# GpSimd's weight splits in four pieces, placed behind each norm's tiles, in a six-stage decoder kernel

## The chip, the cores and the metric

One Trainium2 chip, 8 NeuronCores. Each core computes one of the 8 sequences on its own; all run the same program and exchange nothing. A core has five engines: TensorE (PE: matrix products, results to PSUM banks), VectorE (DVE), ScalarE (ACT), GpSimd (POOL) and SyncE (SP, here the queue that issues the DMAs). The metric is the device time in microseconds of the slowest core; lower is better.

## The reference

Six residual sublayers on x of shape (8, 256, 512), all float32:

```python
def reference(x, ctx, ...):
    x = x + attention(layernorm(x), causal=True, heads=16)      # L0_attn, with biases
    x = x + feature_attention(layernorm(x), ctx)                # softmax over q^T k / sqrt(512), axis 1; times ctx
    x = x + ffn(layernorm(x))                                   # fp8 operands, gelu(x wg0) * (x wg1), then w_linear
    x = x + attention(layernorm(x), causal=False, heads=16)     # L1_attn
    x = x + head_cross_attention(layernorm(x), ctx)             # 8 heads, over blocks of 32 rows
    x = x + moe(layernorm(x))                                   # 8 experts, top 2, plus a shared expert
    return x
```

`layernorm` subtracts the row mean and divides by the square root of variance plus 1e-5. In the last sublayer softmax(x gate_w^T) gives the two experts of a row and their factors, and each expert is silu(x w1^T) * (x w2^T) w3^T with a hidden width of 352.

## The kernel before

**Numbers.** Most products are done in bf16 with float32 split into an upper and a lower half: ScalarE rounds a value to bf16 (upper), another engine subtracts that from the original (lower), and TensorE sums three products. A *split* is that subtraction. For weights it is `tensor_tensor(lower, whole, upper, subtract)` in `convert_pool` (L464, on GpSimd) or `convert_vector` (L453, on VectorE), after `convert_scalar` (L442) has written the upper half. The MLP's weights are only cast to fp8 (L444 on ScalarE, L456 on VectorE).

**Weights.** 30 loads pass through three staging slots in order; each load comes in two halves (`part` 0 and 1) of 1024 columns for attention weights and 1536 for the others. Loads 0 to 3 are attention 0, 4 to 11 the MLP, 12 to 15 attention 1, and 16 to 29 groups of the experts (two hidden tiles each). `load_sync` runs on SP's queue in order and waits before load n until load n - 3 has been converted. Item `L170` in a table is load 17, half 0. Expert loads go round four buffers: 16 and 17 to the two halves of `freg`, 18 and 19 to those of `wreg`, 20 and 21 to `freg` again.

**Order.** Each engine works through its own table in `PLANS`, stage by stage, strictly in order; engines meet only at semaphores. TensorE, ScalarE and VectorE have one table per stage, GpSimd one for the whole program. The letters that matter here: `N` a norm, `T` a tile turned for TensorE and split, `H` twelve dummy products that keep TensorE busy (L611), `L` a conversion, `S` on VectorE the row maxima of a head pair (L892, L893, L896, then L902 and L905, which write the negated maximum in two halves), `Q` the division by the softmax sums (L914 reciprocal), `B` exponentials, `R` row copies of the maxima, `C` split of finished heads, `c`/`C` on ScalarE/GpSimd in stage attention 0 the context's two tiles (L981, L987), `w` the gate weights' split (L1598, L1600), and on GpSimd `S` the selection matrix for the experts (`selection_pool`: a clearing to 1 and two selections on 2816 columns, L567 to L572) and `B` the output bias added to x.

**A norm.** Six of them, numbered 0 to 5 (attention 0, feature, MLP, attention 1, head, experts). Per tile of 128 rows VectorE adds the last stage's output, takes statistics (L585 to L589), GpSimd raises the variance to the power -1/2 (`norm_pool`, L599), and VectorE writes y (L592, 512 columns, SBUF to SBUF), tile 0 then tile 1. In the expert stage the gate split stands between y and the turned tiles in VectorE's queue. GpSimd has, directly behind norm 2 the selection matrix, behind norm 3 splits of attention weights and a group, and behind norm 5 four halves of groups 17 and 18; the selection matrix lies where the context was and waits for both context splits. The lower halves of load 19 are split by VectorE at the end of the head stage; the upper halves of load 17 are cast by ScalarE in the head stage.

## Time and profile before

| | us |
|---|---|
| median of 3 runs | 375.51 |
| lowest, highest | 375.35, 376.54 |
| the profiled execution, its own time | 377.21 |
| its span, slowest core (core 4) | 374.5 |
| spans of all cores | 368.7 to 374.5 |

Busy shares of the span: PE 86%, PE weight loads 57%, DVE 65%, ACT 51%, POOL 24%. The stages of core 4 begin about here: attention 0 at 0, feature at 74, MLP at 93, attention 1 at 130, head at 194, experts at 241 us. A timeline row names the start, the duration, the engine, the line, output and inputs with sizes, and in brackets how long the engine stood idle before it and on whom. An instruction that has been issued but cannot proceed counts as busy.

### The profile page before, as it was taken

To read this page: it belongs to the slowest core of one execution; us is meant where nothing else is said; L and a number is where in the kernel's file an instruction comes from. 1 tells how busy PE (TensorE), PEld (TensorE's weight loads), DVE (VectorE), ACT (ScalarE), POOL (GpSimd) and SP (SyncE) were. 2 spreads that over 40 slices of the span, in tenths; PEclk is the share of its full clock that TensorE was granted. 3 is DMA by queue.
4 is the path that set the end of the run, shared out by engine and by line. 5 is a ranking of instruction groups with operands and counts; after the bars stand their busy time and mean duration, and the time that the engine had idled before them with its cause. 6 is when DMAs were issued, how large, how long until landed. Compare 5 with 4: busy or idle time off the path is not lost.

```text
span 374.5 us, 6661 instructions; the slowest of 8 cores (368.7 to 374.5 us)
## 1 busy us (share of the span) xinstructions
PE 320.7 (86%) x2664; PEld 214.6 (57%) x2680; DVE 243.4 (65%) x436; ACT 191.0 (51%) x292; POOL 88.1 (24%) x74
## 2 busy tenths in 40 slices
PE   2098898879696959999899898937999999999996
PEld 2067566453584546766455222435967767876783
DVE  3157779867569664758658989593248496663563
ACT  1554677749157651445727877320445727535330
POOL 6492001017910089100000000094000000016500
PEclk9999999999899887999999999985999999999999
DMA  6989899786500009500000000026503655870001
GB/s 139 310 226 303 263 309 348 234 227 236 193 0 2 1 5 315 195 2 2 3 0 2 0 3 0 2 84 186 238 0 109 209 147 212 262 246 0 2 0 56
DMA packets 10846, 47.46 MB, mean 127 GB/s; under 512 B 1584, under 2 KB 1584, under 8 KB 10816
## 3 DMA queue, kind: packets, MB, share of 16 engines
q1 hardware_dynamic: 10816, 47.04, 39.6%
q8 instruction: 21, 0.34, 0.4%
q14 instruction: 9, 0.07, 0.1%
HBM read 45.64 MB, written 0.52 MB: 123 GB/s over the span
## 4 chain that ended last, share of the span: by engine, by line
PE 62%; DVE 18%; DMA 9%; ACT 7%; issue 2%; POOL 1%; SPq 1%; ACTq 0%; DVEq 0%
PE bank L1526 20%; PE bank L1539 9%; DMA sb_stage<-attn_w 6%; PE bank L697 4%; PE bank L1324 4%; PE bank L671 4%; DMA sb_stage<-mlp_w 3%; PE bank L775 3%; DVE sb_y L592 2%; PE bank L1136 2%; PE bank L788 2%; PE bank L611 2%; PE bank L1319 2%; PE bank L1124 2%; DVE sb_rowmax L1400 1%
## 5 line engine op out<-in xcount | busy, mean ns | idle before, releaser
L464 POOL TENSOR_TENSOR sb_wreg<-sb_stage,sb_wreg 128x1024 bf16<-128x1024 f32 (+1 forms) x16 | 38.1, 2395 | 95.4 <-ACT sb_wreg L442 95.4
L1526 PE MATMUL bank<-sb_yhi_reg,sb_freg 128*128 128x256 bf16 x256 | 47.3, 282 | 6.6 <-DVE sb_ylo_reg L1604 6.6
L442 ACT CAST sb_wreg<-sb_stage 128x1024 bf16<-128x1024 f32 (+1 forms) x28 | 33.4, 1230 | 22.4 <-DMA sb_stage<-attn_w 13.2
L599 POOL TENSOR_TENSOR sb_rstd<-sb_var,sb_neghalf 128x1 f32<-128x1 f32 x12 | 8.2, 679 | 131.5 <-DVE sb_var L589 131.4
L1526 PE MATMUL bank<-sb_ylo_reg,sb_freg 128*128 128x256 bf16 x128 | 36.1, 282 | 0.0
L697 PE MATMUL bank<-sb_yhi_reg,sb_wreg 128*128 128x256 bf16 x128 | 26.9, 304 | 9.7 <-DVE sb_ylo_reg L867 9.6
L1526 PE MATMUL bank<-sb_yhi_reg,sb_wreg 128*128 128x256 bf16 x192 | 33.8, 273 | 0.0
L1526 PEld LDWEIGHTS bank<-sb_yhi_reg,sb_freg 128*128 128x128 bf16 x256 | 25.9, 101 | 11.1 <-DVE sb_ylo_reg L1604 6.8
L1574 ACT ACTIVATE sb_work<-bank 128x256 f32<-128x256 f32 x28 | 10.6, 381 | 31.3 <-PE bank L1526 31.3
L1526 PE MATMUL bank<-sb_ylo_reg,sb_wreg 128*128 128x256 bf16 x96 | 26.2, 273 | 0.0
L611 PEld LDWEIGHTS bank<-sb_ident 128*128 128x128 bf16 x384 | 23.1, 101 | 2.2 <-issue 1.4
L611 PE MATMUL bank<-sb_ident 128*128 128x128 bf16 x384 | 24.0, 225 | 0.0
L442 ACT CAST sb_freg<-sb_stage 128x1536 bf16<-128x1536 f32 x16 | 23.0, 1470 | 0.2 <-PE bank L1539 0.2
L671 PE MATMUL bank<-sb_split,sb_place 128*96 128x256 bf16 x128 | 19.0, 277 | 4.8 <-DVE sb_split L872 3.3
L453 DVE TENSOR_TENSOR sb_freg<-sb_stage,sb_freg 128x1536 bf16<-128x1536 f32 x10 | 17.5, 1754 | 8.6 <-ACT sb_freg L442 8.6
L1580 ACT CAST sb_work<-sb_work 128x256 bf16<-128x256 f32 x28 | 11.1, 403 | 23.1 <-DVE sb_work L1663 20.1
L697 PEld LDWEIGHTS bank<-sb_yhi_reg,sb_wreg 128*128 128x128 bf16 x128 | 14.0, 109 | 13.6 <-DVE sb_ylo_reg L867 8.9
L1539 PE MATMUL bank<-sb_freg,sb_work 128*128 128x512 bf16 x92 | 20.8, 379 | 0.2
L1400 DVE TENSOR_REDUCE sb_rowmax<-bank 128x1 f32<-128x512 f32 x32 | 19.9, 682 | 1.5 <-PE bank L1297 1.4
L1663 DVE TENSOR_TENSOR sb_work<-sb_work,bank 128x256 f32<-128x256 f32 x28 | 11.7, 420 | 13.7 <-PE bank L1526 13.2
L1526 PEld LDWEIGHTS bank<-sb_yhi_reg,sb_wreg 128*128 128x128 bf16 x192 | 18.8, 98 | 3.0
L1667 DVE TENSOR_TENSOR sb_work<-sb_work 128x256 bf16<-128x256 f32 x28 | 14.9, 553 | 7.5 <-ACT sb_work L1580 7.3
(186 smaller groups left out, 723.8 us busy)
## 6 DMA issues: line engine op xcount, KB each, us to landing
sb_stage<-moe_w SPq DMA_DIRECT2D x28, 768.0 KB, 6.3
sb_stage<-mlp_w SPq DMA_DIRECT2D x16, 768.0 KB, 11.7
sb_stage<-attn_w SPq DMA_DIRECT2D x16, 512.0 KB, 8.7
sb_x<-x SPq DMA_DIRECT2D x2, 256.0 KB, 3.1
sb_bias_v<-attn_bv SPq DMA_DIRECT2D x1, 512.0 KB, 12.4
sb_bias_o<-attn_bo SPq DMA_DIRECT2D x1, 512.0 KB, 13.6
sb_selreg<-ctx SPq DMA_DIRECT2D x1, 512.0 KB, 14.1
sb_ct<-ctx_t SPq DMA_DIRECT2D x1, 512.0 KB, 9.8
```

The lines of the kernel that those rows point to most:

```text
L442: nc.scalar.copy(there[0], whole).then_inc(s.hi[n], 1)
L453: nc.vector.tensor_tensor(there[1], whole, there[0], ALU.subtract).then_inc(s.lo[n % SLOTS][part], 1)
L464: nc.gpsimd.tensor_tensor(there[1], whole, there[0], ALU.subtract).then_inc(s.lo[n % SLOTS][part], 1)
L611: nc.tensor.matmul(bank[:, 0:P], m.ident16[:, :], m.ident16[:, :], start=True, stop=True)
L671: ins = nc.tensor.matmul(out, stat, mov, start=(n == 0), stop=(n == len(terms) - 1))
L697: ins = nc.tensor.matmul(bank[:, 0:S], stat, mov, start=(c == 0 and n == 0), stop=(c == KC - 1 and n == 2))
L1324: ins = nc.tensor.matmul(dst[32 * r:32 * r + 32, :], stat(r), h.prob[:, k, r, :], start=(k == 0), stop=(k == KC - 1))
L1400: nc.vector.tensor_reduce(m.rowmax[:, half, at:at + 1], h.A[n % 3][:, :], AX.X, ALU.max).then_inc(s.ha_free, 1)
L1526: ins = nc.tensor.matmul(bank[t % 2][:, 0:S], w[which][:, c, :], y[:, c, :], start=(c == 0 and k == 0), stop=(c == KC - 1 and k == 2))
L1539: ins = nc.tensor.matmul(x.O[i][:, :], hid[t % 4][:, rows], w3[w], start=(t == 0 and k == 0), stop=(t == TILES - 1 and k == 2))
L1663: nc.vector.tensor_tensor(x.hid[t % 4], scaled, x.H2[b][:, 0:S], ALU.mult).then_inc(s.hid_ready, 1)
L1667: nc.vector.tensor_tensor(x.h_lo[t % 4], x.hid[t % 4], x.h_hi[t % 4], ALU.subtract).then_inc(s.hid_lo, 1)
```

## The change

GpSimd's splits are cut into four instructions over a quarter of the columns each, of which the last signals. GpSimd's table gets a new item `y` (norms 1, 3, 4, 5): a wait for the tiles of that norm to be written (norm 3, 5) or split (1, 4). The selection matrix `S` moves from behind norm 2 to before norm 1, and ScalarE's second context cast `c1`, on which it depends, from late in attention 0 to behind `Z020`. The gate split `w` moves from VectorE's expert table to attention 0, with a buffer of its own. The splits of loads 17 and 18 move from behind norm 5 to behind norm 4; those of load 19 go from VectorE to GpSimd in the same place; the upper halves of load 17 go from ScalarE's head table to attention 1. The small query and key biases get a semaphore of their own.

```diff
@@ attn0
         "ACT": """
-L000 L010 L011 T0 T1 L020 L001 L021 P10 P00 P11 P01 Z000 L030 L031 c0 Z101 Z110 Z111 P12 P02 R00 Z020 L041 P03
+L000 L010 L011 T0 T1 L020 L001 L021 P10 P00 P11 P01 Z000 L030 L031 c0 Z101 Z110 Z111 P12 P02 R00 Z020 c1 L041 P03
...
         "DVE": """
...
-S20 V0 L070 L061 L071 Q0 S21 P13 C0 Q1 S30 S31 L081 Q2 C1 C2 Q3 C3 L091
+S20 V0 L070 L061 L071 w Q0 S21 P13 C0 Q1 S30 S31 L081 Q2 C1 C2 Q3 C3 L091
@@ program
-I M N0 L010 L011 K L020 L021 B0 C0 C1 N1 L120 L121 L130 L131 N2 S N3 L140 L141 L150 L151 L160 L161 B1 N4 N5 L170
-L180 L171 L181 G L270 L271 L280 L281
+I M N0 L010 L011 K L020 L021 B0 C0 C1 S N1 y1 L120 L121 L130 L131 N2 N3 y3 L140 L141 L150 L151 L160 L161 B1 N4 y4
+L170 L171 L180 L181 L190 L191 N5 y5 G L270 L271 L280 L281
@@ convert_pool
-    nc.gpsimd.tensor_tensor(there[1], whole, there[0], ALU.subtract).then_inc(s.lo[n % SLOTS][part], 1)
+    w = whole.shape[-1] // POOL_PIECES
+    for k in range(POOL_PIECES):
+        cols = slice(k * w, (k + 1) * w)
+        ins = nc.gpsimd.tensor_tensor(there[1][:, cols], whole[:, cols], there[0][:, cols], ALU.subtract)
+    ins.then_inc(s.lo[n % SLOTS][part], 1)
@@
+def norm_done_pool(pool, nc, m, s, norm):
+
+    if norm == NORM["head"]:
+        pool.wait_ge(s.hy_lo, NT)
+    elif norm == NORM["feature"]:
+        pool.wait_ge(s.fy_lo, NT)
+    else:
+        pool.wait_ge(*y_tile_ready(s, norm, NT - 1))
@@ load_sync
-    sp.dma_start(m.bias_qk[:, :, :], dram["attn_bqk"]).then_inc(s.bias_in, 16)
+    sp.dma_start(m.bias_qk[:, :, :], dram["attn_bqk"]).then_inc(s.bias_qk_in, 16)
@@ attention_scalar
-            act.wait_ge(s.bias_in, 48)
+            act.wait_ge(s.bias_qk_in, 16)
```

GpSimd from the context's second split to the splits behind norm 3; `sb_c_lo` is the context's lower part, `sb_selreg` the selection matrix, `sb_rstd` a norm's 1/sigma, two tiles each. Before:

```order
L987 TENSOR_TENSOR sb_c_lo<-sb_selreg,sb_c_hi 128x512 x2
L599 TENSOR_TENSOR sb_rstd<-sb_var,sb_neghalf 128x1 x2
L464 TENSOR_TENSOR sb_wreg<-sb_stage,sb_wreg 128x1024 x4
L599 TENSOR_TENSOR sb_rstd<-sb_var,sb_neghalf 128x1 x2
L567 MEMSET sb_selreg 128x2816
L569 AFFINE_SELECT sb_selreg<-sb_selreg 128x2816
L572 AFFINE_SELECT sb_selreg<-sb_selreg 128x2816
L599 TENSOR_TENSOR sb_rstd<-sb_var,sb_neghalf 128x1 x2
L464 TENSOR_TENSOR sb_wreg<-sb_stage,sb_wreg 128x1024 x4
```

and now:

```order
L1006 TENSOR_TENSOR sb_c_lo<-sb_selreg,sb_c_hi 128x512 x2
L574 MEMSET sb_selreg 128x2816
L576 AFFINE_SELECT sb_selreg<-sb_selreg 128x2816
L579 AFFINE_SELECT sb_selreg<-sb_selreg 128x2816
L606 TENSOR_TENSOR sb_rstd<-sb_var,sb_neghalf 128x1 x2
L470 TENSOR_TENSOR sb_wreg<-sb_stage,sb_wreg 128x256 x16
L606 TENSOR_TENSOR sb_rstd<-sb_var,sb_neghalf 128x1 x4
L470 TENSOR_TENSOR sb_wreg<-sb_stage,sb_wreg 128x256 x16
```

The selection matrix has left the place behind norm 2's two `sb_rstd` rows and stands behind `sb_c_lo`; each 1024-column split is four of 256.

GpSimd from the bias added in attention 1 to the expert stage. Before:

```order
L952 TENSOR_TENSOR sb_x<-sb_x,sb_bias_o 128x512 x2
L599 TENSOR_TENSOR sb_rstd<-sb_var,sb_neghalf 128x1 x4
L464 TENSOR_TENSOR sb_freg<-sb_stage,sb_freg 128x1536
L464 TENSOR_TENSOR sb_wreg<-sb_stage,sb_wreg 128x1536
L464 TENSOR_TENSOR sb_freg<-sb_stage,sb_freg 128x1536
L464 TENSOR_TENSOR sb_wreg<-sb_stage,sb_wreg 128x1536
L1685 MEMSET sb_work 128x256
```

and now:

```order
L971 TENSOR_TENSOR sb_x<-sb_x,sb_bias_o 128x512 x2
L606 TENSOR_TENSOR sb_rstd<-sb_var,sb_neghalf 128x1 x2
L470 TENSOR_TENSOR sb_freg<-sb_stage,sb_freg 128x384 x8
L470 TENSOR_TENSOR sb_wreg<-sb_stage,sb_wreg 128x384 x16
L606 TENSOR_TENSOR sb_rstd<-sb_var,sb_neghalf 128x1 x2
L1706 MEMSET sb_work 128x256
```

24 pieces now stand between norm 4 and norm 5, eight of them for load 19, and none between norm 5 and the last buffer clearing.

ScalarE at the end of attention 1; `sb_heads_hi` is item `C`, the copies to `sb_qreg` are `R`, the rows into `sb_work` exponentials. Before:

```order
L837 ACTIVATE sb_work<-bank 128x512 x3
L843 CAST sb_heads_hi<-sb_work 128x256
L828 COPY sb_qreg<-bank 2x2x256 x2
L837 ACTIVATE sb_work<-bank 128x512 x4
L843 CAST sb_heads_hi<-sb_work 128x256 x2
L442 CAST sb_wreg<-sb_stage 128x1536 x2
L1357 CAST sb_yhi_reg<-sb_y 128x512 x2
```

and now:

```order
L854 ACTIVATE sb_work<-bank 128x512 x3
L860 CAST sb_heads_hi<-sb_work 128x256
L445 CAST sb_freg<-sb_stage 128x1536
L845 COPY sb_qreg<-bank 2x2x256 x2
L854 ACTIVATE sb_work<-bank 128x512 x2
L445 CAST sb_freg<-sb_stage 128x1536
L854 ACTIVATE sb_work<-bank 128x512 x2
L860 CAST sb_heads_hi<-sb_work 128x256 x2
L445 CAST sb_wreg<-sb_stage 128x1536 x2
L1376 CAST sb_yhi_reg<-sb_y 128x512 x2
```

The two casts to `sb_freg`, load 17, stand before the row copies and in the middle of the four exponentials.

## Rows read from the trace of the kernel before

**Rows 1.** Page: TensorE clock in 40 slices of 9.4 us; chain by engine
```profile
PEclk9999999999899887999999999985999999999999
...
PE 62%; DVE 18%; DMA 9%; ACT 7%; issue 2%; POOL 1%; SPq 1%; ACTq 0%; DVEq 0%
```

**Rows 2.** VectorE timeline, last norm: start us, us, engine, line, operation, tiles
```profile
243.88 0.54 DVE L592 TENSOR_SCALAR sb_y<-sb_x,sb_mv,sb_rstd 128x512 f32<-128x512 f32 x1
244.86 3.31 DVE L592 TENSOR_SCALAR sb_y<-sb_x,sb_mv,sb_rstd 128x512 f32<-128x512 f32 x1 [0.44 <-POOL sb_rstd L599]
248.09 3.06 DVE L1598 CAST sb_work<-sb_gate_w 128x32 bf16<-128x32 f32 x1
251.19 3.02 DVE L1600 TENSOR_TENSOR sb_work<-sb_gate_w,sb_work 128x32 bf16<-128x32 f32 x1
```

**Rows 3.** Timeline of GpSimd, the same stretch: the third of four splits
```profile
251.08 3.08 POOL L464 TENSOR_TENSOR sb_freg<-sb_stage,sb_freg 128x1536 bf16<-128x1536 f32 x1
```

**Rows 4.** TensorE timeline before the expert stage, then at the third norm
```profile
241.20 4.86 PE L611 MATMUL bank<-sb_ident 128*128 128x128 bf16 x84
...
255.47 0.39 PE L1526 MATMUL bank<-sb_yhi_reg,sb_freg 128*128 128x256 bf16 x1 [6.58 <-DVE sb_ylo_reg L1604]
...
138.79 0.37 PE L697 MATMUL bank<-sb_yhi_reg,sb_wreg 128*128 128x256 bf16 x1 [0.93 <-DVE sb_ylo_reg L867]
```

**Rows 5.** Windows: busy us (instructions) by engine, TensorE clock, DMA share, GB/s
```profile
250.00:251.00 1.00, 0.00 (x0) 0.00 (x0) 1.00 (x1) 0.81 (x1) 1.00 (x1) 0.69 0.90 375
...
260.00:261.00 1.00, 1.00 (x8) 0.78 (x7) 0.13 (x1) 0.00 (x0) 0.00 (x0) 0.69 0.92 248
...
255.00:260.00 5.00, 4.53 (x22) 3.23 (x23) 0.41 (x1) 0.38 (x1) 2.47 (x2) 0.50 0.78 213
...
76.00:82.00 6.00, 3.93 (x47) 2.91 (x46) 3.93 (x9) 3.47 (x4) 1.34 (x2) 1.00 0.74 203
```

**Rows 6.** Timelines of VectorE and of GpSimd at the second and third norm
```profile
96.95 2.63 DVE L592 TENSOR_SCALAR sb_y<-sb_x,sb_mv,sb_rstd 128x512 f32<-128x512 f32 x1 [0.45 <-POOL sb_rstd L599]
...
134.08 2.33 DVE L592 TENSOR_SCALAR sb_y<-sb_x,sb_mv,sb_rstd 128x512 f32<-128x512 f32 x1 [0.44 <-POOL sb_rstd L599]
...
86.86 8.50 POOL L464 TENSOR_TENSOR sb_wreg<-sb_stage,sb_wreg 128x1024 bf16<-128x1024 f32 x4 [8.25 <-ACT sb_wreg L442]
...
96.86 2.44 POOL L567 MEMSET sb_selreg<- 128x2816 bf16 x1
```

**Rows 7.** Timeline of VectorE, the scalings that end the feature stage
```profile
86.54 0.35 DVE L1059 TENSOR_SCALAR sb_work<-sb_ct,sb_small 128x256 f32<-128x256 f32 x1
...
89.31 1.97 DVE L1059 TENSOR_SCALAR sb_work<-sb_ct,sb_small 128x256 f32<-128x256 f32 x1
```

**Rows 8.** GpSimd and VectorE timelines: context split, selection matrix, attention 0
```profile
63.80 1.16 POOL L987 TENSOR_TENSOR sb_c_lo<-sb_selreg,sb_c_hi 128x512 bf16<-128x512 f32 x1 [31.28 <-ACT sb_c_hi L981]
...
102.03 2.53 POOL L572 TENSOR_SCALAR_AFFINE_SELECT sb_selreg<-sb_selreg 128x2816 bf16<-128x2816 bf16 x1
...
40.78 0.96 DVE L456 CAST sb_freg<-sb_stage 128x1536 fp8e4<-128x1536 f32 x1 [1.86 <-DMA sb_stage<-mlp_w]
...
53.66 0.96 DVE L456 CAST sb_freg<-sb_stage 128x1536 fp8e4<-128x1536 f32 x1 [0.95 <-DMA sb_stage<-mlp_w]
...
64.05 0.93 DVE L902 TENSOR_SCALAR sb_negmax<-sb_rowmax 128x4 bf16<-128x4 f32 x1
```

**Rows 9.** Windows: one stretch of attention 0, columns as above
```profile
54.00:60.00 6.00, 5.11 (x69) 3.60 (x67) 5.90 (x12) 3.29 (x8) 0.00 (x0) 1.00 1.00 330
```

**Rows 10.** Timeline of ScalarE at the end of attention 1
```profile
181.61 0.58 ACT L828 COPY sb_qreg<-bank 2x512 bf16<-2x512 bf16 x1 [0.31 <-PE bank L741]
...
183.35 2.30 ACT L837 ACTIVATE sb_work<-bank 128x512 f32<-128x512 f32 x4
```

**Rows 11.** Timelines of VectorE and of TensorE, head stage, first half of the maxima
```profile
205.99 0.17 DVE L1406 TENSOR_SCALAR sb_negmax<-sb_rowmax 128x8 bf16<-128x8 f32 x1
...
206.42 0.61 PE L1306 MATMUL bank<-sb_ident,sb_negmax 128*2 128x128 bf16 x8
```

More of the change, by code:

```diff
@@ L60 @@
 RING = 4
+POOL_PIECES = 4
 NORM = {"attn0": 0, "feature": 1, "mlp": 2, "attn1": 3, "head": 4, "experts": 5}
@@ L290, in __init__ @@
         self.bias_in = sem("bias_in")
+        self.bias_qk_in = sem("bias_qk_in")
         self.context_in = sem("context_in")
@@ L877, in fill @@
             v.wait_ge(s.f_full, f.full)
+            if layer == 0:
+                v.wait_ge(s.bias_in, 32)
             nc.vector.tensor_tensor(a.vals[:, at[0], :], bank[:, :], m.bias_v[:, layer, :], ALU.add)\
@@ L924, in add_before @@
         add_feed_forward(v, nc, m, s, i)
-    steps = {"N": lambda: norm_vector(v, nc, m, s, a.norm, add_before), "S": maxima, "Q": normalise, "C": lower_heads}
+    steps = {"N": lambda: norm_vector(v, nc, m, s, a.norm, add_before), "S": maxima, "Q": normalise, "C": lower_heads, "w": lambda: gate_weights_vector(v, nc, m, s)}
     for item in order(a.name, "DVE"):
@@ L948, in bias_pool @@
     if layer == 0:
-        pool.wait_ge(s.bias_in, 48)
+        pool.wait_ge(s.bias_in, 32)
     pool.wait_ge(*y_tile_ready(s, norm, NT - 1))
@@ L1463, in __init__ @@
         self.row = work[:, 3600:3600 + 4 * NT].rearrange("p (k i) -> p k i", k=4)
-        self.gw16 = work[:, 3616:3616 + KC * E].bitcast(BF16).rearrange("p (w c e) -> p w c e", w=2, c=KC)
+        self.gw16 = m.gw16[:, :, :, :]
         self.comb_t = work[:, 4096:4096 + S // 2].bitcast(BF16)
@@ L1587, in expert_scalar, with gate_weights_vector @@
             steps[item[0]](*whole_number(item))
+def gate_weights_vector(v, nc, m, s):
+    v.wait_ge(s.gate_w_in, 16)
+    nc.vector.tensor_copy(m.gw16[:, 0], m.gate_w[:, :, :]).then_inc(s.gw_parts, 1)
+    v.wait_ge(s.gw_parts, 1)
+    nc.vector.tensor_tensor(m.gw16[:, 1], m.gate_w[:, :, :], m.gw16[:, 0], ALU.subtract).then_inc(s.gw_parts, 1)
 def expert_vector(v, nc, m, s):
@@ L1672, in add_output @@
             nc.vector.tensor_tensor(m.x[:, i, :], m.x[:, i, :], x.O[i][:, :], ALU.add).then_inc(s.x_done, 1)
-    steps = {"N": lambda: norm_vector(v, nc, m, s, x.norm, add_before), "w": gate_weights, "T": turned, "g": gate_step,
+    steps = {"N": lambda: norm_vector(v, nc, m, s, x.norm, add_before), "T": turned, "g": gate_step,
              "m": hidden, "l": lower_hidden, "A": add_output}
```

18 lines of the change are left out of this document (7 added, 11 removed).

## The prediction

> **What bounds the kernel now.** I read the chain of work that ended last first [rows 1]: 62% of the span is TensorE, 18% VectorE, 9% DMA. In the expert stage the chain is TensorE without a break, so nothing else there is worth anything; time can only be won in front of it, where a norm stands between two stages and TensorE has nothing to do but wait. The timeline of VectorE over the last norm shows why that wait is long [rows 2]. Writing y for tile 0 takes 0.54 us; the same instruction for tile 1 takes 3.31. The two instructions that split the gate weights, on 32 columns, take 3.06 and 3.02. GpSimd meanwhile runs four splits of 1536 columns, each some 3.1 us; one of them begins at 251.08 [rows 3], in the very moment in which VectorE's cast ends (251.15), and VectorE's next instruction then lasts until 254.21, when that split is over. So a VectorE instruction with its data in SBUF stands until the GpSimd instruction in progress is finished, and gets in at its end. The second and third norms show it too [rows 6]: y of tile 1 takes 2.63 us under the clearing of the selection matrix (2.44 us) and 2.33 us under a split of 1024 columns. TensorE's idle time also costs clock: it was granted less than full in the window from 250 us on, half (1.2 of 2.4 GHz) until 260, and full within the microsecond after [rows 5].
>
> The profiled execution has a span of 374.5 us and took 377.2; it lies 1.7 above the median of 375.5. The sum below is a difference within it, and I take it off the median.
>
> **The last norm.** In the changed order GpSimd is done with the three expert groups long before, and the gate split is gone. y of tile 1 then ends 0.55 after 244.86, at 245.4. From there to the first product took, at the third norm, from 136.41 (end of y) to 138.79, 2.4 us, with one transpose, one ScalarE copy and one VectorE difference [rows 4, 6]. Here the dummy products that keep TensorE busy end only at 246.06, so the transpose of tile 0 comes after them and the tile 1 one behind it, 0.6 more: 248.4 against 255.47 [rows 4]. **-7.1.** What is late next is that TensorE queue itself. The clock: it fell more than 4 us after the dummy products' end; with products again at 248.4 the gap has only some 2 us, like the 2 us idle in the window 76 to 82, which kept a clock of 1.00 [rows 5]. Between 255.5 and 260.7 half the work was lost: **-2.6**, bounds 0 and -2.6.
>
> **The second and third norm.** At the third, GpSimd now waits for y before its splits: tile 1 ends at 134.6 and not 136.4, and with tile 0 no longer in one queue with it, products start 2.1 us earlier (1.8 to 2.1). At the second, the selection matrix is gone from behind the norm (2.63 - 0.55 = 2.1 us), and the last VectorE scaling in the feature stage, 1.97 us against 0.35 [rows 7], waits at most for a quarter of a split: 1.2 less. But GpSimd must first finish four halves of attention weights, 8.50 us from 86.86 [rows 6], before it may compute the tiles' 1/sigma. It ends at 95.4, just in time for them; as sixteen pieces it ends later, and part of VectorE's gain is not taken up. A piece's own cost is not in this trace. The 512 columns of a context split take 1.16 us [rows 8], a split of 1024 takes 2.12 (8.50/4): 0.96 for 512 columns and 0.2 us for the instruction, of which some may overlap with the next. Ends: 0 and 0.2 a piece, 0 and 2.4 us for twelve further instructions; I take 0.12, 1.4 us, nearer the upper row, as back-to-back splits overlap a little. So the second norm's tile 1 is done 1.5 us earlier (1.1 to 2.6). Together **-3.6.**
> [...]
> Both gaps become shorter, and both were followed by a dip of the clock, the digits 8, 8, 8, 7 in slices 10 and 13 to 15 [rows 1]. Not falling at all would give up to 3.6 us; 4 us of half-idle TensorE remain in each, so I take a third: **-1.3**.
>
> **What is given back, attention 0.** The selection matrix now follows the second context split, whose ScalarE copy is moved from 63.1 to just behind a copy that ends near 38.1. GpSimd then splits until 40.1, clears 2816 columns (2.44 us) and runs two selections (2.59 and 2.53): busy until about 48. In the old place these hid in the MLP's products. Here VectorE works 5 to 6 us in 6 [rows 9]. Its cast of an MLP half at 40.78 [rows 8] comes into the clearing and is over at 43.2, not 41.7. The negated row maxima also stand under GpSimd: 0.93 us at 64.05, under a context split, where the like in the head stage takes 0.17 [rows 8, 11]. Behind the cast the next such pair meets the first selection (until 45.6) and its second half the other (48.1): in the old order it was done at 43.2, so VectorE is 5 us late. It stood for DMA 0.6 and 0.95 us before the casts at 50.9 and 53.66, and that takes up some: 3.7 us reach the reciprocal at 54.5. If its second instruction slips in between the two selections, 2.0. From there VectorE is full [rows 9] and the delay goes through to the end. The two gate instructions are now in this queue, 0.35; 0.76 comes back at 64.05. **+3.0**, bounds +1.3 and +4.6. TensorE queues behind VectorE there for its placements, and SP's queue behind the same casts for free staging slots; the next loads lie 7 us ahead of their use. The separate semaphore for the small bias frees ScalarE at 22.0 from two large ones, but its queue then stands for the landing of a weight half at 29.7 anyway: 0, at best -0.3.
> Where the row shows contention with one input (y, the casts), the Trainium skill (SBUF — State Buffer, Who interferes with whom) adds: two SBUF inputs contend only with a GpSimd instruction that reads. By that rule the second maxima instruction is free under the clearing, but not under the selections, where I place it.
>
> **Given back, attention 1.** Both casts of group 17 (1.47 us each) stand in ScalarE's last exponentials [rows 10]. The first begins at 181.3 in 0.3 us of idle time and pushes the two row copies by 0.6; the second stands in full between exponentials that ran back to back from 183.35. The products behind them ended last. **+2.0** (1.0 to 2.6). In the head stage they leave, but the chain there is TensorE: 0.
>
> **Given back, head.** 24 pieces of 384 columns run from 200.0, some 0.86 us each, until 221. Row maxima from PSUM I take as free. The negation at 205.99 and its partner behind it, on which TensorE waits at 206.42 [rows 11], each meet a piece: 0.4 and 0.8 us. The same at 211.8; later ones have slack. **+1.5** (0.3 to 2.4). No difference of VectorE is left there, its 3.4 us for group 19 were not in the chain.
>
> **Sum.** -7.1 - 2.6 - 3.6 - 1.3 + 3.0 + 2.0 + 1.5 = -8.1, so 375.5 - 8.1 = **367.4 us**. A difference of 0.3% (1.1 us) is about what a measurement of this kernel tells from none.
>
> **Rivals.**
> *Attention 0 gives back more.* VectorE's delay starves the DMA stream of slots and TensorE, waiting, loses clock there. Price: the upper bound, 4.6, and half of a 5 us gap, 2.5: 4.1 above the forecast, 371.5. For: VectorE is full. Against: the slots are released early. Chance 0.17.
> *Everything hides.* The second maxima instruction slips in, pieces cost nothing, clock returns at both middle norms: -1.7 - 1.1 - 1.5 = 363.1. Chance 0.13.
> *Slower: pieces do not open the port.* GpSimd's pieces carry no wait, so the next may have taken the port before VectorE gets it, and a VectorE instruction stands for a whole half, 3.3 us. It decides in the head stage, from the first negation: two instructions, 1.6 and 3.2 on average, at two points on the chain and 3.3 at a third, less the 1.5 in the sum, 11.4; plus 1.2 lost in the feature stage: 380.0. Against: at 251.08 a VectorE instruction had just got in between two splits with nothing between them. Chance 0.06.
> *It doesn't do what it says.* The pieces' overhead and the moves eat the gain, or y is long for another cause: 375.5. The equality of the durations in three places speaks against it. Chance 0.03.
> *Forecast*, 0.61, own range 364.0 to 370.5.
>
> The range: leaving out the last two rivals and the tails of the first two, **362.0 to 373.0**. Faster 0.91, within 0.3% 0.03, slower 0.06.
>
> **What would show it.** y of tile 1 near 0.55 us at every norm, and no idle TensorE over 3 us between the last dummy products and the experts' first; the clock at 1.00 there. In attention 0 the cast behind the second-group load and the maxima pair at 1 to 3 us, and the reciprocals 2 to 4 us later. ScalarE casts of 1.47 us amid the exponentials before the head stage. Negations of 0.3 to 0.9 us in the head. Wrong would be: pieces of over 1 us, VectorE rows of 3 us in the head, or the start of the head stage later than now by more than the norms give.

## The result, and the profile after

| | us |
|---|---|
| kernel before, median (4 runs beside the changed one) | 376.02 |
| changed kernel, median of 4 (lowest, highest) | 390.3 (388.45, 391.2) |
| ratio, 95% interval | 1.037 (1.033 to 1.041) |
| span of the slowest core of the profiled run (core 6) | 385.1 |

It is 14 us slower; the forecast was 8 us faster. Times here and below are medians of fast runs: some executions of any of these kernels are some per cent slower, at a lower granted clock, and are left out. The page of the changed kernel, its span, TensorE's clock in 40 slices and the chain by engine (before: [rows 1]):

```profile
span 385.1 us, 6754 instructions; the slowest of 8 cores (383.3 to 385.1 us)
PEclk9999999999898999699989868989999999999999
PE 63%; DVE 17%; DMA 6%; ACT 5%; POOL 5%; issue 2%; SPq 1%; ACTq 0%; POOLq 0%; DVEq 0%
```

The last norm did what was wanted. VectorE's timeline there (start us, us, engine, line, operation), against 3.31, 3.06 and 3.02 us in [rows 2]:

```profile
263.92 0.54 DVE L599 TENSOR_SCALAR sb_y<-sb_x,sb_mv,sb_rstd 128x512 f32<-128x512 f32 x1
264.90 0.55 DVE L599 TENSOR_SCALAR sb_y<-sb_x,sb_mv,sb_rstd 128x512 f32<-128x512 f32 x1 [0.44 <-POOL sb_rstd L606]
```

The loss stands in two rows of VectorE, one in attention 1 and one in the head. Each is a negation of a few row maxima, which takes 0.17 us elsewhere [rows 11]:

```profile
148.06 7.79 DVE L921 TENSOR_SCALAR sb_negmax<-sb_rowmax 128x4 bf16<-128x4 f32 x1
...
214.13 0.26 DVE L1425 TENSOR_SCALAR sb_negmax<-sb_rowmax 128x8 bf16<-128x8 f32 x1
214.43 0.83 DVE L1428 SCALAR_TENSOR_TENSOR sb_negmax<-sb_rowmax,sb_negmax 128x8 bf16<-128x8 f32 x1
...
221.62 7.53 DVE L1425 TENSOR_SCALAR sb_negmax<-sb_rowmax 128x8 bf16<-128x8 f32 x1
```

GpSimd's timeline over the same stretches. A row with x16 is sixteen pieces without a gap:

```profile
136.36 10.07 POOL L470 TENSOR_TENSOR sb_wreg<-sb_stage,sb_wreg 128x256 bf16<-128x256 f32 x16 [0.66 <-DVE sb_y L599]
146.39 6.99 POOL L470 TENSOR_TENSOR sb_freg<-sb_stage,sb_freg 128x384 bf16<-128x384 f32 x8
153.34 2.48 POOL L971 TENSOR_TENSOR sb_x<-sb_x,sb_bias_o 128x512 f32<-128x512 f32 x2
...
208.22 7.00 POOL L470 TENSOR_TENSOR sb_freg<-sb_stage,sb_freg 128x384 bf16<-128x384 f32 x8 [2.04 <-DVE sb_ylo_reg L1410]
215.18 13.93 POOL L470 TENSOR_TENSOR sb_wreg<-sb_stage,sb_wreg 128x384 bf16<-128x384 f32 x16
```

The first stall ends at 155.85, GpSimd's queue at 155.82 (153.34 + 2.48). The second ends at 229.15, the queue at 229.11. So VectorE did not stand for a piece (0.87 us) and not for a half (3.5 us), but for all that GpSimd had left to do, across the ends of halves and across the first of the two bias additions. The two requests at 214.13 and 214.43 in the same queue did get in at the next piece's end. All eight cores show it: 7.78 or 7.79 us in attention 1, 7.48 to 8.49 in the head. In the chain of work that ended last both stand in full, with nothing beside them:

```profile
148.06 7.80 DVE sb_negmax L921
156.10 0.59 PE bank L758 x4
...
221.62 7.54 DVE sb_negmax L1425
229.41 1.01 PE bank L1325 x8
```

TensorE runs dry in both and loses clock. Windows, with the columns of [rows 5]: at 152 to 156 and 224 to 228 it does nothing and is granted half, 1.2 GHz, and it is still at half in the next window, in which it works again:

```profile
148.00:152.00 4.00, 1.98 (x19) 1.53 (x16) 3.96 (x2) 0.95 (x2) 4.00 (x6) 1.00 0.97 308
152.00:156.00 4.00, 0.00 (x0) 0.00 (x0) 3.96 (x3) 0.00 (x0) 3.82 (x4) 0.52 1.00 257
156.00:160.00 4.00, 3.68 (x16) 2.45 (x18) 3.05 (x8) 1.18 (x2) 0.00 (x0) 0.50 0.95 304
...
224.00:228.00 4.00, 0.00 (x0) 0.00 (x0) 4.00 (x1) 0.00 (x0) 4.00 (x5) 0.50 0.68 235
228.00:232.00 4.00, 2.59 (x12) 1.25 (x13) 3.52 (x6) 1.16 (x2) 1.11 (x2) 0.50 0.74 253
```

For stage by stage I take as marks the starts of the first y of each norm in VectorE's timeline, each the median of eight cores, and the median span. A column is the time from mark to mark: the stages of the table "until" that norm. The experiments below stand in the same table.

| us | attention 0 | feature | MLP | attention 1 | head | experts |
|---|---|---|---|---|---|---|
| before | 77.4 | 18.6 | 37.2 | 61.4 | 47.2 | 130.4 |
| changed | 80.0 | 20.0 | 34.6 | 70.1 | 58.4 | 121.3 |
| e1 one piece | 79.1 | 18.4 | 34.1 | 64.5 | 56.0 | 121.3 |
| e2 before, cut | 77.6 | 20.0 | 37.2 | 66.2 | 46.8 | 122.9 |
| e3 piece waits | 79.8 | 21.4 | 35.6 | 61.8 | 48.3 | 121.3 |
| e7 cut where asked | 76.2 | 18.4 | 33.8 | 61.6 | 49.0 | 121.3 |
| e8 casts in head | 76.1 | 18.4 | 33.7 | 57.8 | 52.4 | 121.2 |
| e10 two pieces | 81.7 | 18.9 | 34.3 | 62.9 | 52.4 | 121.5 |
| e17 before, cut, waits | 78.7 | 21.4 | 37.2 | 58.1 | 47.4 | 121.3 |
| e18 fastest | 76.3 | 18.4 | 33.6 | 57.9 | 48.7 | 121.3 |

Changed less before: +2.6, +1.4, -2.6, +8.7, +11.2, -9.1, together +12.2 of span. Programs that are the same in a stage differ there by up to 1.1 us in attention 0 (80.0 in the changed kernel, 78.9 in e4; 79.1 in e1, 79.9 in e13) and by up to 0.6 elsewhere; smaller differences are not read.

### The profile page after: what moved, and what is told of

Its sections match the earlier page's. It is cut to its first block, busy times and chain, and to the rows that moved or that the text cites. A ratio compares the mean times of both kernels' runs of the same rounds, so it can differ in the third digit from the quotient of the medians.

```text
span 385.1 us, 6754 instructions; the slowest of 8 cores (383.3 to 385.1 us)
## 1 busy us (share of the span) xinstructions
PE 324.7 (84%) x2680; PEld 215.0 (56%) x2680; DVE 244.2 (63%) x434; ACT 191.5 (50%) x292; POOL 107.5 (28%) x148
## 4 chain that ended last, share of the span: by engine, by line
PE 63%; DVE 17%; DMA 6%; ACT 5%; POOL 5%; issue 2%; SPq 1%; ACTq 0%; POOLq 0%; DVEq 0%
PE bank L1545 19%; PE bank L1558 9%; PE bank L714 5%; PE bank L688 5%; POOL sb_wreg L470 4%; PE bank L1343 4%; DMA sb_stage<-mlp_w 3%; PE bank L628 3%; DMA sb_stage<-attn_w 3%; PE bank L792 2%; PE bank L1338 2%; DVE sb_negmax L921 2%; DVE sb_negmax L1425 2%; PE bank L805 2%; DVE sb_rowmax L1419 2%
## 5 line engine op out<-in xcount | busy, mean ns | idle before, releaser
L470 POOL TENSOR_TENSOR sb_wreg<-sb_stage,sb_wreg 128x256 bf16<-128x256 f32 (+1 forms) x72 | 53.5, 777 | 96.2 <-ACT sb_wreg L445 95.6
L1545 PE MATMUL bank<-sb_yhi_reg,sb_freg 128*128 128x256 bf16 x256 | 44.9, 273 | 1.6 <-DVE sb_ylo_reg L1625 1.6
L1545 PE MATMUL bank<-sb_ylo_reg,sb_freg 128*128 128x256 bf16 x128 | 34.9, 273 | 0.0
L714 PE MATMUL bank<-sb_yhi_reg,sb_wreg 128*128 128x256 bf16 x128 | 25.6, 294 | 9.8 <-DVE sb_ylo_reg L884 7.9
L1545 PE MATMUL bank<-sb_yhi_reg,sb_wreg 128*128 128x256 bf16 x192 | 33.8, 273 | 0.0
L1545 PEld LDWEIGHTS bank<-sb_yhi_reg,sb_freg 128*128 128x128 bf16 x256 | 25.0, 98 | 5.2 <-DVE sb_ylo_reg L1625 1.8
L470 POOL TENSOR_TENSOR sb_freg<-sb_stage,sb_freg 128x384 bf16<-128x384 f32 x24 | 21.4, 924 | 3.6 <-DVE sb_ylo_reg L1410 2.0
L1599 ACT CAST sb_work<-sb_work 128x256 bf16<-128x256 f32 x28 | 11.1, 402 | 21.7 <-DVE sb_work L1684 18.7
L1558 PE MATMUL bank<-sb_freg,sb_work 128*128 128x512 bf16 x96 | 21.7, 379 | 0.0
L1393 ACT ACTIVATE sb_work<-bank 128x512 f32<-128x512 f32 x32 | 17.6, 595 | 7.9 <-PE bank L1338 7.0
L714 PEld LDWEIGHTS bank<-sb_yhi_reg,sb_wreg 128*128 128x128 bf16 x128 | 13.4, 105 | 13.3 <-DVE sb_ylo_reg L884 7.2
L854 ACT ACTIVATE sb_work<-bank 128x512 f32<-128x512 f32 (+1 forms) x32 | 16.4, 543 | 8.4 <-PE bank L772 5.4
```

Of the source, the lines that this page charges most:

```text
L470: ins = nc.gpsimd.tensor_tensor(there[1][:, cols], whole[:, cols], there[0][:, cols], ALU.subtract)
L714: ins = nc.tensor.matmul(bank[:, 0:S], stat, mov, start=(c == 0 and n == 0), stop=(c == KC - 1 and n == 2))
L854: nc.scalar.activation(a.prob[:, g % 2, k, 2 * pair:2 * pair + 2, q0:S], a.B[k][:, :].rearrange("p (j n) -> p j n", j=2)[:, :, q0:S], ACT.Exp,
L1393: nc.scalar.activation(h.prob[:, k, r, :], h.B[i % 2][:, :], ACT.Exp, scale=h.scale).then_inc(s.h_exp, 1)
L1545: ins = nc.tensor.matmul(bank[t % 2][:, 0:S], w[which][:, c, :], y[:, c, :], start=(c == 0 and k == 0), stop=(c == KC - 1 and k == 2))
L1558: ins = nc.tensor.matmul(x.O[i][:, :], hid[t % 4][:, rows], w3[w], start=(t == 0 and k == 0), stop=(t == TILES - 1 and k == 2))
```

## The experiments

**The theory**: GpSimd's pieces, issued one behind another with no wait, let VectorE in at first, but late in a queue not until it is empty. The rivals: the moved work costs it, or the form of the negation does.

**Whole splits again (e1).** `POOL_PIECES = 4` becomes 1.

> The changed kernel with every split of Pool whole again (one instruction per half in place of four); all moves kept. Theory A (a VectorE operation from SBUF to SBUF that asks for the port while Pool's instructions follow one another without a wait stands until the whole queue is through, and only the cut makes such queues): the two negated maxima that stood 7.79 us in attention 1 and 7.53 us in the head get in at the next whole split, at most 3.1 us each, and about 10 to 14 us of the 14 lost come back: 376 to 380 us, or less if the negations fall near a boundary. Rival B (the moved work costs it: selection matrix in attention 0, two casts of load 17 in attention 1, six halves in the head): cutting is free, and it stays at 386 to 391 us. Rival C (the clock was lost for another reason): time stays above 384 us although the two stalls are gone.

378.06 us, ratio 1.008 (1.005 to 1.011). 12 of the 14 us came back with every move in place, so it is the cutting that costs, with these moves in place; what the moves cost by themselves is told with e17. The long stalls are gone: 2.78 us in attention 1; in the head 3.01 and 2.14, each until the split in progress ended. What is still lost is mostly in the head, 56.0 us against 47.2: there the waits of 3.01 and 2.14 us for whole splits stand in the chain.

**The cut alone (e2).** The kernel before, with this for its one instruction:

```diff
-    nc.gpsimd.tensor_tensor(there[1], whole, there[0], ALU.subtract).then_inc(...)
+    w = whole.shape[-1] // 4
+    for k in range(4):
+        cols = slice(k * w, (k + 1) * w)
+        ins = nc.gpsimd.tensor_tensor(there[1][:, cols], whole[:, cols], there[0][:, cols], ALU.subtract)
+    ins.then_inc(...)
```

> The kernel before with nothing but the cut: each of Pool's splits as four pieces of a quarter of the columns, no wait between them. Theory A: Pool's queue behind the norm of attention 1 is about 1.7 + 0.9 us longer, so the negated maxima there, which came just as Pool ended (151.01), stand for some us; the head of the kernel before has two splits less on Pool, and these also stand at the norm's end. The y of the norms stand for a whole queue instead of one split where the splits follow at once (up to 8 us at norm 2 and norm 4, where four to six halves were queued): slower by 8 to 25 us, 384 to 400 us. Rival B: the cut alone changes the time by no more than the pieces' own price, 375 to 378 us, or gives the forecast's norms, 366 to 372 us.

375.45 us, ratio 1.000 (0.997 to 1.003). The time lies in the rival's range, but by chance: the rival had no stall in it, and theory A had far too many. The last norm won 7.5 us without a move; attention 1, with a stall of 6.94 us, lost 4.8 and the feature stage 1.4. VectorE at the last norm, under sixteen pieces that began at 250.89, and the stall:

```profile
250.95 1.13 DVE L596 TENSOR_SCALAR sb_y<-sb_x,sb_mv,sb_rstd 128x512 f32<-128x512 f32 x1 [0.44 <-POOL sb_rstd L603]
252.00 0.89 DVE L1602 CAST sb_work<-sb_gate_w 128x32 bf16<-128x32 f32 x1
252.92 0.84 DVE L1604 TENSOR_TENSOR sb_work<-sb_gate_w,sb_work 128x32 bf16<-128x32 f32 x1
...
151.13 6.94 DVE L906 TENSOR_SCALAR sb_negmax<-sb_rowmax 128x4 bf16<-128x4 f32 x1
```

My expectation that y would stand for a whole queue was wrong: early in a queue each request gets in at the next piece. The stall came in the 20th instruction of one (the 21st on one core), 12.7 us into it.

**A wait between pieces (e3).** In the changed kernel:

```diff
+        if k < POOL_PIECES - 1:
+            m.pieces += 1
+            ins.then_inc(s.piece, 1)
+            pool.wait_ge(s.piece, m.pieces)
```

> The changed kernel with a wait between the pieces: each piece adds one to a semaphore, and the next of the same half waits for it. Theory A in its strict form (the port opens only when Pool has to wait for something): it opens at every piece, the two negations stand at most 0.9 us each, and the time comes to what the forecast said plus the pieces' waits, 370 to 378 us. Theory A' (Pool's own wait is no matter, VectorE stands in line behind whatever comes without a real gap): the two stalls stay at 7 to 8 us and the time is 388 to 392 us. Rival B: 386 to 391 us whatever the stalls do.

371.57 us, ratio 0.990 (0.985 to 0.994): 18.7 us less than the changed kernel. The two stages give it, 70.1 to 61.8 and 58.4 to 48.3; the feature stage and the MLP lose 2.4 between them. The same two negations now:

```profile
149.34 0.71 DVE L927 TENSOR_SCALAR sb_negmax<-sb_rowmax 128x4 bf16<-128x4 f32 x1
...
220.24 0.88 DVE L1431 TENSOR_SCALAR sb_negmax<-sb_rowmax 128x8 bf16<-128x8 f32 x1
```

**Another form of the negation (e4).**

```diff
-nc.vector.tensor_scalar(m.negmax[:, half, :, 0], m.rowmax[:, half, :], -1.0, None, ALU.mult)
+nc.vector.scalar_tensor_tensor(out=m.negmax[:, half, :, 0], in0=m.rowmax[:, half, :], scalar=-2.0,
+                               in1=m.rowmax[:, half, :], op0=ALU.mult, op1=ALU.add)
```

> The changed kernel with the negation of the row maxima in attention 0, attention 1 and the head written as one operation with two inputs, rowmax * -2 + rowmax, in place of rowmax * -1; the same result. In the trace the two-input form that follows (L1428) stood only 0.83 us, one piece, where the one-input form (L1425, L921) stood 7.5 and 7.8 us. If it is the one-input form that is shut out for a whole queue, the two stalls fall to under 0.9 us and the time to 371 to 378 us. If any operation that asks for the port is shut out and L1428 was lucky, the stalls stay at 7 to 8 us and the time at 387 to 392 us. Rival B: stalls gone, time 384 us or more.

389.18 us, ratio 1.037 (1.033 to 1.042), stalls of 7.78 and 8.48 us. The form is no matter; L1428 had only asked earlier.

**The queue measured by itself (e5, e9).** GpSimd subtracts in queues; VectorE reduces from PSUM for a set time, then asks for 128 x 8 elements of SBUF.

> Leaves out the whole computation (writes zeros): Pool runs queues of subtractions like its splits, VectorE spends the time until its request on reductions from PSUM (about 0.65 us each) and then asks once, for 128 x 8 elements from SBUF to SBUF. Seventeen queues: 24 pieces of 384 columns with the request after 3, 8, 12, 16 and 20 reductions; 7 whole ones of 1536 columns with it after 3 and 20; 24 pieces with a semaphore count each, with a count and a wait on it each, with a count and a wait at every fourth, with a count at every fourth and a wait that is long met; 48 pieces of 192, 12 of 768; a chain of six requests; a sum of two inputs and a cast after 20. In the runs so far requests 6 to 7 us into a queue of 0.87 us pieces got in at the next piece (0.26 and 0.83 us), requests 11.7 to 13.4 us into one stood to its end (7.5 to 8.5 us). Theory A1 (what counts is how many instructions Pool has started since it last really waited): the request after 3 and 8 reductions waits under 0.9 us, after 16 and 20 it stands to the queue's end (about 10 and 7 us); waits at every piece and at every fourth keep it under 0.9 us; a count alone and a wait long met don't; whole ones let it in at the next, within 3.1 us, at any time; 12 pieces of 768 let it in or not by their number. Theory A2 (what counts is time since the queue began): whole ones stand to the end too. Theory A3 (chance of the moment): no order in delay.

> Leaves out the whole computation (writes zeros), queues of Pool as in the first such run, where every request up to the 14th piece of 384 columns (11.8 us) got in at the next boundary, within 0.87 us, while one made at the 24th piece of 192 columns (11.9 us) stood to the queue's end, 12.5 us. In the changed kernel requests at the 15th to 18th instruction of a queue stood to its end (7.5 to 8.5 us). Theory A1 (count of instructions Pool started since it last waited for something not yet there; the limit lies between the 14th and the 15th or 16th): 24 pieces of 384 columns: the request after 20 reductions gets in, those after 22 to 30 (15th to 21st piece) stand to the end, 8.2 us down to 3.5; 24 of 768 columns (1.6 us): after 35 reductions (20 us, 13th) in, after 46 (27 us, 17th) to the end, 11 us; 20 whole ones, request after 90 (52 us, 17th): to the end, about 9 us; 48 of 192 columns: after 10 (12th) in, after 14 (17th) to the end, 16 us; waits long met or counts alone don't help (about 5.7 us); a wait at the twelfth helps (under 0.9 us); a chain that begins at the 12th piece: first requests in, one past the 15th to the end. Theory A2 (time, about 12 us, decides): 768 columns after 35 stand to the end, 192 columns after 14 (8.2 us) get in. Theory A3 (the piece must be short): whole ones and 768 columns always get in at the next.

The first of the two missed its theory in part: requests after 16 and 20 reductions, in the 11th and 14th instruction, got in at the next end, where a stall was expected. Only the queue of 48 short pieces shut VectorE out, and the second run was made to tell count from time. From both, in the order of the queue's instruction that was running when VectorE asked (time since the queue's start over the spacing of its instructions, 0.869 us for 384 columns); the values are one core's, and the others agree within 0.06 us but where a row says so:

| queue | asked during | VectorE took, us | got in |
|---|---|---|---|
| 24 of 384 columns | 6th, 9th, 11th, 14th | 0.66, 0.87, 0.22, 0.43 | next end |
| the same | 15th, 0.68 us before its end | 0.70 | next end, on seven cores |
| the same, core 4 | 15th, 0.65 us before its end | 8.48 | queue's end |
| the same | 15th, 0.08 us before its end | 7.93 | queue's end |
| the same | 16th, 17th, 18th, 21st | 7.33, 6.73, 5.54, 3.14 | queue's end |
| 24 of 768 columns (1.60 us) | 14th (20.8 us), 15th (23.8 us) | 1.61, 0.22 | next end |
| the same | 18th (27.3 us) | 10.98 | queue's end |
| 20 of 1536 columns (3.05 us) | 18th (53.7 us) | 7.34 | queue's end |
| 48 of 192 columns (0.51 us) | 12th | 0.31 | next end |
| the same | 17th (8.2 us), 24th (11.8 us) | 16.12, 12.54 | queue's end |
| 24 of 384, each with a count; or waits long met | 18th | 5.53, 5.54 | queue's end |
| the same, GpSimd waits for its own 12th | 18th | 0.44 | next end |
| 40 clearings of 384 columns (0.36 us) | 33rd (11.8 us) | 0.16 to 0.50 | next end or the one behind it |

Two of these in VectorE's timeline, the second one 0.6 us later in its queue, and GpSimd's queue of the second one:

```profile
38.41 0.70 DVE L1791 TENSOR_SCALAR sb_work<-sb_rowmax 128x8 f32<-128x8 f32 x1
...
60.11 7.93 DVE L1791 TENSOR_SCALAR sb_work<-sb_rowmax 128x8 f32<-128x8 f32 x1
```

```profile
47.12 20.89 POOL L1758 TENSOR_TENSOR sb_freg<-sb_stage,sb_wreg 128x384 bf16<-128x384 f32 x24 [0.21 <-DVE sb_small L1780]
```

For these subtractions it is the number of instructions since GpSimd last waited for something that was not there yet. It is not time: 8.2 us were too many with short ones, 23.8 not with long ones. It is not the piece: whole splits do it too, at the 18th. A single request got in at every end up to the 14th instruction's. At the 15th's it got in on some cores and not on others, and at no later one. The kernel agrees: stalls began in the 15th (four cores, head), the 16th, and the 18th (attention 1: 16 pieces, and 1.67 us into the next eight). Two things are left open. The clearings, which only write, did not shut a request out at the 33rd, so the count is not shown for every kind of instruction. And six requests two pieces apart, begun in the 13th, all got in, up to the 23rd, each in at most 0.76 us. In the kernel, requests served in the 7th and 8th did not help one in the 15th.

**Fewer instructions, or fewer waits (e6, e10, e11).** e6 waits for its own count at the end of each half, `pool.wait_ge(*converted(s, n, part))`; e10 sets `POOL_PIECES = 2`; e11 has the wait of e6 only behind the second halves of loads 15 and 18.

> The changed kernel, four pieces per half without a wait between them, but at the end of each half Pool waits for that half's own count before it goes on. Theory A1 (a real wait of Pool every four instructions keeps the port open at each piece): the two negated maxima stand at most 0.9 us and the time is 370 to 373 us, as with a wait at every piece (371.57) or a little less. If only a wait directly behind the running piece opens the port: they stand up to one half, 2.5 and 3.5 us, and it takes 372 to 376 us. If waits at halves don't help: 388 us or more.

> The changed kernel with two pieces per half, no wait between them. The queue in attention 1 is then 8 + 4 + 2 = 14 instructions, the one in the head 12. By the count theory no request comes past the 14th: each gets in at the next boundary, the two long stalls are at most 1.6 us, and it takes 369 to 374 us. If back-to-back pieces as such shut VectorE out, or the time since the queue began does: the stalls stay at 6 us or more and it takes 385 us or more.

> The changed kernel with two waits added and nothing else: Pool waits for its own last piece behind load 15 (in attention 1, after 16 pieces) and behind the two halves of load 18 (in the head). The long-standing requests of the changed kernel then come at the 2nd piece and at the 7th after such a wait. Count theory: both under 0.9 us, time 370 to 374 us, so two waits give back 16 to 20 us. Otherwise: stalls to the end of the queue, 385 us or more.

e6: 373.43 us, ratio 0.993 (0.990 to 0.997), stalls at most 0.92 us in the two stages. e11: 372.08 us, 0.989 (0.982 to 0.995): two waits give back 18 of 390 us. There, on six cores, a request in the 15th instruction of the head stood over that one's end, 1.55 us, and got in where the wait stood. e10: 376.77 us, 0.998 (0.995 to 1.001): the stalls went as the count says, at most 1.56 us, but the time missed its range. Its windows in the head say why, beside those of e3 (same columns):

```profile
208.00:212.00 4.00, 1.83 (x11) 0.96 (x12) 3.83 (x5) 1.71 (x3) 4.00 (x3) 0.77 0.73 264
212.00:216.00 4.00, 4.00 (x11) 1.15 (x10) 2.93 (x5) 2.74 (x5) 4.00 (x4) 0.50 0.74 226
216.00:220.00 4.00, 2.79 (x13) 0.93 (x11) 3.93 (x5) 1.68 (x3) 4.00 (x3) 0.50 0.78 217
220.00:224.00 4.00, 4.00 (x11) 1.17 (x11) 2.88 (x5) 3.03 (x5) 0.58 (x1) 0.53 0.79 264
```

```profile
208.00:212.00 4.00, 2.45 (x16) 1.07 (x15) 3.97 (x8) 2.48 (x5) 3.77 (x5) 1.00 0.72 206
212.00:216.00 4.00, 3.21 (x18) 1.14 (x19) 3.93 (x8) 3.33 (x8) 3.76 (x5) 1.00 0.73 206
216.00:220.00 4.00, 3.64 (x19) 0.88 (x18) 3.99 (x7) 3.76 (x6) 3.77 (x5) 1.00 0.72 219
```

Waits of 1.5 us left TensorE busy for 1.83 us of four, and its clock fell in that window and was half for the next 12; waits of 0.8 us left it 2.45 and the clock stayed. The head took 52.4 us and 48.3. So a quarter with its wait (0.14 us for a further instruction: four took 3.48 us in e9 where a whole one took 3.05; 0.12 for the wait: 7.74 us for eight pieces with six waits, 7.00 without) is worth its price here, and a half is too long.

**What attention 0 lost (e13, e14, e7).** e13 leaves attention 0's own loads whole, e14 puts the selection matrix behind the MLP norm's second tile; both keep e3's waits. e7 does both, and leaves loads 12 and 13 whole as well:

```diff
-B0 C0 C1 S N1 y1 L120 L121 L130 L131 N2 N3 y3 ...
+B0 C0 C1 N1 y1 L120 L121 L130 L131 N2 y2 S N3 y3 ...
-    w = whole.shape[-1] // POOL_PIECES
+    pieces = POOL_PIECES if n >= MOE0 - 2 else 1
```

> The run with a wait at every piece (371.57), with the splits of attention 0's own loads whole again; the selection matrix stays in attention 0. In that run Pool's first eight pieces took 7.6 us, against two of 2.12 us before, and the first products of queries and keys stood behind them. If the cut is what attention 0 lost: the next norm's first variance comes 2 to 3 us earlier (76 in place of 78.3, median of the cores), 369 to 370 us. If the matrix is: less than 1 us, 371 to 372 us. If the loads' arrival covers both: no change here or in the next.

> The run with a wait at every piece (371.57), with the selection matrix behind the norm of the feed-forward (after its second tile) in place of attention 0; all else, the early cut too, stays. Forecast of the document: the matrix costs 3.0 us in attention 0 (1.3 to 4.6), so the next norm comes 1.5 to 3 us earlier and it takes 368.5 to 370 us if nothing stands behind the matrix at its new place. If the early cut was the cause: under 1 us, 371 to 372 us.

> Pieces with a wait between them, but only for the halves of the output projection of attention 1 (load 14), the value half (load 15) on to the expert groups; the loads of attention 0 and the first two of attention 1 are whole again, and the selection matrix stands behind the norm of the feed-forward (after its second tile), where VectorE has 5.5 us without work. Against the run with a wait at every piece (371.57): attention 0 gives back about 2 us (no VectorE instruction under the selection matrix, no cut splits ahead of the first projections), the feature stage about 3 us (the norm's power stands behind 8.5 us of splits on Pool, not 11.6). Theory: 365 to 368 us. Rival: the gains in attention 0 are hidden by its loads, and the selection matrix costs as much behind the norm: 369 to 372 us.

e13: 372.05 us, the feature norm's mark at 79.9. e14: 372.97 us, mark at 78.6. e7: 365.05 us, ratio 0.971 (0.968 to 0.973), mark at 76.2. Alone, they gain 0 and 1.2 us against e3's 79.8, no more than that stage's spread, and nothing in the time; together they gain 3.6. It looks as if each delay were covered by the other; no trace was read for that. The feature stage fell from 21.4 to 18.4 us, since GpSimd computes the norm's power behind its splits: sixteen pieces with waits took 11.58 us in e3, four whole ones 8.49 in e1.

**The two casts (e8, e15, e16).** Out of attention 1's tail into the head, after exponentials t03 and t07 (e8), t07 and t0D (e15), t0A and t11 (e16), with GpSimd's order 18, 19, 17:

```diff
-... B210 B211 C1 L170 R30 R31 B300 B301 L171 B310 B311 C2 C3 L180 L181
+... B210 B211 C1 R30 R31 B300 B301 B310 B311 C2 C3 L180 L181
-... r00 z12 z13 t00 t01 t02 t03 t04 ...
+... r00 z12 z13 t00 t01 t02 t03 L170 t04 ...
```

> The run before with ScalarE's two casts of load 17 moved out of the tail of attention 1 into the head (after its exponentials t03 and t07), and Pool's splits in the head in the order 18, 19, 17. The forecast put these casts at 2.0 us in the tail of attention 1 (1.0 to 2.6), where two of 1.47 us stand between the last exponentials. If that holds and the head hides them: 1.0 to 2.6 us less than the run before it. Rival: the head's exponentials set the pace of TensorE there, and the casts cost the same 2.9 us: no gain, or a loss of up to 1 us.

> The run with the casts of load 17 in the head (364.1 us) with them further back, after the exponentials t07 and t0D in place of t03 and t07. There they stood between the first exponentials, TensorE stood idle and its clock was 0.50 for 8 us, so the head lost 3.4 us, as much as attention 1 had won (3.8). If it is the place: the head takes 50.7 us as without them, and the time is 360.5 to 362 us. If the casts cost the head their 2.9 us wherever they stand: 363.5 to 364.5 us.

> As the run before it, the casts after t0A and t11. If the earlier place still takes the clock down: 360.5 to 362 us here. The rival: Pool's splits of load 17 then end behind the norm at the head's end (first variance near 227 us, the last cast near 226), so that the norm's power waits for them: 1 to 3 us more than the run before it.

e8: 364.13 us, 0.9 less than e7, just short of what was expected and not more than their runs overlap; attention 1 takes 3.9 us less, the head 3.5 more. More than the casts' own 2.9 us went out of attention 1, and windows show what came with it: in e7, with casts at 174.40 and 178.61, TensorE is busy for 1.70 us of four and its clock falls; in e8 it is busy for 3.10 and the clock stays. All eight cores of e7 ran at less than full clock in the last 16 us of that stage, none of e8:

```profile
176.00:180.00 4.00, 1.70 (x12) 0.78 (x12) 2.19 (x3) 3.41 (x6) 0.00 (x0) 0.97 0.00 0
180.00:184.00 4.00, 3.27 (x32) 1.58 (x32) 0.42 (x1) 1.36 (x4) 0.00 (x0) 0.50 0.01 4
184.00:188.00 4.00, 3.67 (x15) 1.47 (x13) 2.61 (x3) 0.40 (x1) 0.00 (x0) 0.68 0.00 0
```

```profile
176.00:180.00 4.00, 3.10 (x39) 1.60 (x40) 2.11 (x5) 2.17 (x5) 0.00 (x0) 1.00 0.01 4
180.00:184.00 4.00, 4.00 (x20) 1.84 (x19) 2.27 (x3) 0.41 (x1) 0.00 (x0) 1.00 0.00 0
```

In e8's head TensorE's clock is half in its turn:

```profile
204.00:208.00 4.00, 3.46 (x14) 1.38 (x15) 2.46 (x5) 2.63 (x5) 3.77 (x5) 0.50 0.00 0
208.00:212.00 4.00, 3.18 (x8) 0.56 (x6) 2.24 (x4) 3.48 (x5) 3.69 (x6) 0.50 0.26 48
```

e15: 361.92 us, e16: 361.84. With later casts most cores keep the clock: from 200 to 216 it was below full on six of eight cores in e8 (down to 0.68), on two in e15 (0.89) and on two in e16 (0.90, 0.94). The head goes back to 49.0 us in e16. Its rival, a norm held up by the last splits, did not come.

**Two pieces in the best order (e12).** e8 with two pieces per half and no waits.

> The run with the casts of load 17 in the head (364.1 us) with two pieces per half without waits in place of four with waits (loads 14 to 19; loads of attention 0 and the first two of attention 1 whole). Queues of 4 x 2 + 2 x 2 + 2 = 14 and 12 instructions. Count theory: no long stall; a request waits for up to 1.06 or 1.54 us in place of 0.9, Pool's splits take less: 363 to 366 us. If a stall to the end appears: 370 us or more.

368.24 us, ratio 0.979 (0.974 to 0.985), above its range: no long stall, but 1.55 us in the head (199.78), and half clock from 208 to 216, as in e10.

**Nothing moved (e17), and the fastest (e18).** e17 is the kernel before with the cut and e3's waits. e18 is e16 again.

> The kernel before with four pieces per half, each waiting for the one ahead of it; nothing is moved. In the run with the cut alone (no waits) the last norm took 7.6 us less, but one negated maximum of attention 1 stood 6.94 us, and the sum was zero. With waits that stall should be under 0.9 us: 368 to 370 us. If the waits (0.10 us for each piece) and longer splits eat the gain: 373 us or more.

> The kernel of the run with the casts after t0A and t11 once more, for its interval against the kernel before: 361 to 363 us, ratio 0.96 to 0.97.

e17: 368.02 us, ratio 0.979 (0.973 to 0.984). So the cut is worth some 8 us once the port is kept open (the spans fell by 8.1), and the moves, as they stand in the changed kernel, cost some 4 (e3 less e17: 3.6 in the time, 4.1 in the spans). e18: 360.42 us, a little under its range, ratio 0.959 (0.955 to 0.963), 4.1% faster than the kernel before.

## Why the prediction was wrong

The step that failed is the one on the head: "The negation at 205.99 and its partner behind it ... each meet a piece: 0.4 and 0.8 us", and with it the lack of any such term for attention 1. It took every end of a GpSimd instruction for an opening, however long the queue. The rows for that ([rows 2, 3, 6]) held requests in the first, second and third instruction of a queue; 24 pieces in a row were never in the trace. The first pair in the head behaved as written (0.26 and 0.83 us). The next negation, in the 16th instruction, stood 7.53, and one in attention 1 stood 7.79; with the clock the two cost 18.4 us (last rows below).

| term | forecast | measured, and from what |
|---|---|---|
| last norm and clock | -9.7 | -9.1, experts column |
| second and third norm, clock | -4.9 | -1.2 up to the third norm's mark (changed less before), -3.3 behind it (attention 1, e17 less before) |
| attention 0 | +3.0 | +2.6 |
| casts in attention 1 | +2.0 | +3.7 (e3 less e17), 3.9 (e7 less e8) |
| head, without the stall | +1.5 | +1.1 (e3 less before) |
| stall and half clock, attention 1 | none | +8.3 (changed less e3) |
| stall and half clock, head | none | +10.1 (changed less e3) |

The rows add up to the +12.2 of span. The norms and the head's small price came out near their size. A piece's price, taken as 0.12 us, was 0.14: twelve further instructions made 8.50 us into 10.19. By so much more the second norm's power comes later: the feature stage is 1.4 us longer, and 2.6 come back behind its mark.

Attention 0 came out near its size, within the spread of that stage. That the selection matrix is what costs there is borne out: with the early splits whole, taking the matrix away moves the mark from 79.9 (e13) to 76.2 (e7), 3.7 us. The forecast left out the cut splits ahead of the first products, eight pieces in 7.02 us; with the matrix elsewhere they cost 0.2 us, within the spread (e2 less before), and with waits 2.4 (e14 less e7). Why e7 is 1.2 us under the kernel before was not traced.

The casts in attention 1 were undersized by 1.7 us. The forecast bounded them by their own length and idle time on ScalarE, and gave TensorE's clock no term there. The windows of e7 and e8 show what was missing: with the casts the clock is half for some 3 us at the end of the stage on five cores and for some 7 on three, without them it is full.

The rival "pieces do not open the port" came nearest to the mechanism and had a chance of 0.06. It was priced by one half, 3.3 us, and so gave 380.0; the queue was the unit. It was set aside because of 251.08, where VectorE had got in between two splits: true, for the third split of a queue.

Why the 14th or 15th instruction is the last to let a request in is not shown. The Trainium skill (GPSIMD Engine Reference, section Instruction dispatch) says that a GpSimd core starts its share of the next instruction when it is done with its own of the last, while others still work. Cores that drift apart in this way would at some point never be idle together, and a wait on the last result would bring them together again. That would fit the count and that only real waits help. It does not say why clearings are spared, and no trace here shows single cores: it is a guess. The Trainium skill (SBUF — State Buffer, section Who interferes with whom) says that whoever issues first has the shared ports for the whole instruction. Here that held for the first 14 or 15 of a queue; behind them it was the whole queue.
